# Memory stage: context scaled in place on VectorE and GpSimd, then turned by plain transposes

### Which function is being tuned?

```
phi = cumsum(omega * exp(log_scale) / sqrt(position))
cm_real, cm_imag = x * cos(phi), x * sin(phi)
mem_real, mem_imag = cumsum(cm_real) / position, cumsum(cm_imag) / position
ret_real = mem_real * cos(phi) + mem_imag * sin(phi)
ret_imag = mem_imag * cos(phi) - mem_real * sin(phi)
context = concatenate([cm_real, cm_imag, ret_real, ret_imag])   # 512 per token
h = layernorm(context) * ln_gamma + ln_beta
h = gelu(h @ W1.T + b1) @ W2.T + b2
return x + h
```

### What does the change do?

The diagonal matrices go. VectorE multiplies the context rows of tiles 0 and 1 of a chunk in place by their inverse root, GpSimd those of tiles 2 and 3, behind its `xs`; TensorE then transposes the blocks, after both. VectorE writes the next inverse roots only when GpSimd has read the last ones.

```diff
                 def turn(k, f):
-                    need(pe, S["diag"], k + 1)
+                    need(pe, S["scaled"], 2 * (k + 1))
+                    need(pe, S["scaled_too"], 2 * (k + 1))
                     need(pe, S["turn_kept"], 4 * k + f - 1)
                     for u in range(PER_CHUNK):
-                        last = mm(p_c[:, f % 2, u * D:(u + 1) * D], ctx[:, k % 3, u, f, :],
-                                  diag[:, k % 2, u, :], start=True, stop=True)
+                        last = nc.tensor.transpose(p_c[:, f % 2, u * D:(u + 1) * D],
+                                                   ctx[:, k % 3, u, f, :], ident)
                     last.then_inc(S["turned"], 1)
...
                         tt(by_tile(xs[:, n % 2, :]), by_tile(plus[:]),
                            g.x[:, n * PER_CHUNK:(n + 1) * PER_CHUNK, :], ALU.add
                            ).then_inc(S["xs"], 1)
+                    if inside(n, CHUNKS):
+                        need(pool, S["rinv"], n + 1)
+                        for u in range(2, PER_CHUNK):
+                            row = ctx[:, n % 3, u, :, :].rearrange("p f d -> p (f d)")
+                            nc.gpsimd.tensor_scalar(row, row, rinv[:, u:u + 1], None, ALU.mult
+                                                    ).then_inc(S["scaled_too"], 1)
...
                     if inside(n, CHUNKS):
                         need(dve, S["root"], n + 1)
+                        need(dve, S["scaled_too"], 2 * n)
                         v.reciprocal(rinv[:], root[:]).then_inc(S["rinv"], 1)
                         need(dve, S["rinv"], n + 1)
-                        need(dve, S["turned"], 4 * (n - 1))
-                        v.tensor_tensor(diag[:, n % 2, :, :], each(ident),
-                                        bc(rinv[:].rearrange("p (u o) -> p u o", o=1),
-                                           PARTS, PER_CHUNK, D), ALU.mult).then_inc(S["diag"], 1)
+                        for u in range(2):
+                            row = ctx[:, n % 3, u, :, :].rearrange("p f d -> p (f d)")
+                            v.tensor_scalar(row, row, rinv[:, u:u + 1], None, ALU.mult
+                                            ).then_inc(S["scaled"], 1)
```

More of the change, by code:

```diff
@@ L1470, in memory_block @@
             "half", "square", "spread", "var", "root", "rinv"))
-        diag = m.sb("diag", [PARTS, 2, PER_CHUNK, D])
         ctx_t = m.sb("ctx_t", [PARTS, 4, CTOK])
@@ L1483, in memory_block @@
             "sum_kept", "phi", "turns", "whole", "part", "wave", "cm", "mem", "prod", "ret",
-            "bn", "var_step", "var", "root", "rinv", "diag", "turned", "turn_kept", "mixed",
+            "bn", "var_step", "var", "root", "rinv", "scaled", "scaled_too", "turned", "turn_kept", "mixed",
             "hidden", "gelu", "out", "plus", "xs", "x", "stats")}
```

### Where does the old version spend its time?

One profiled execution on the slowest core, in us unless ns is written; L12 is line 12 of the kernel. 1 busy time (PEld: TensorE's weight loads), 2 busy tenths in 40 slices (PEclk: granted clock), 3 DMA queues, 4 the chain that ended last, 5 costly groups with the idle time before them and its releaser, 6 DMA issues. The chain is left out here.

```text
span 1798.6 us, 44713 instructions
## 1 busy us (share of the span) xinstructions
PE 1507.5 (84%) x16437; PEld 1167.3 (65%) x16437; DVE 1073.6 (60%) x2861; ACT 1045.6 (58%) x2079; POOL 545.5 (30%) x568
## 2 busy tenths in 40 slices
PE   4899959999589993486677766899997799998898
PEld 2588837777467773376676744566764488886676
DVE  4333348888867772233435455998764476766863
ACT  1732258998378874064545553667753566664484
POOL 0000023333045550766775047411110143342000
PEclk9899979999689995587988868999998899999899
DMA  6599977776101112133444211000002212111101
GB/s 223 157 232 243 240 210 222 209 209 188 62 25 29 28 29 77 54 115 101 117 132 122 80 52 46 20 1 1 1 1 56 81 56 61 58 59 28 62 25 71
DMA packets 181308, 169.95 MB, mean 94 GB/s; under 512 B 21409, under 2 KB 165937, under 8 KB 178353
## 3 DMA queue, kind: packets, MB, share of 16 engines
q1 hardware_dynamic: 172978, 151.32, 29.9%
q0 software_dynamic: 8192, 16.79, 3.2%
HBM read 88.81 MB, written 65.09 MB: 86 GB/s over the span
## 5 line engine op out<-in xcount | busy, mean ns | idle before, releaser
L710 POOL TENSOR_TENSOR core_spread<-core_top,g_delta 128x512 bf16<-128x512 bf16 x192 | 200.2, 1043 | 368.6 <-DVE core_top L768 310.5
L755 DVE TRANSPOSE_TENSOR_REDUCE core_top<-core_p_s 128x32 bf16<-128x1024 f32 x192 | 240.0, 1250 | 112.0 <-PE core_p_s L893 109.2
L802 ACT ACTIVATE core_prob<-core_p_s 128x1024 f32<-128x1024 f32 x192 | 196.6, 1024 | 107.2 <-PE core_p_s L861 103.0
L893 PEld LDWEIGHTS core_p_s<-core_qm,core_kst 64*128 64x128 f32 x3072 | 191.0, 191 | 79.8 <-issue 70.5
L893 PE MATMUL core_p_s<-core_qm,core_kst 64*128 64x128 f32 x3072 | 227.7, 289 | 10.2 <-ACT core_qm L829 7.5
L911 PE MATMUL core_p_o<-core_vb,core_prob 128*64 128x36 f32 x6144 | 216.9, 227 | 9.6 <-DVE core_on L788 8.8
L911 PEld LDWEIGHTS core_p_o<-core_vb,core_prob 128*64 128x64 f32 x6144 | 195.5, 138 | 35.8 <-issue 12.4
L819 ACT ACTIVATE core_kst<-attn_kt,g_const 128x256 f32 (+1 forms) x384 | 162.9, 498 | 14.7 <-PEq L483 12.1
L1127 POOL DMA_INDIRECT rows_to_experts<-moe_xn,experts_index x128 | 123.9, 968 | 95.7 <-ACT moe_xn L1251 41.5
L1276 ACT ACTIVATE moe_act_t<-moe_p_h,moe_held 128x128 f32<-128x128 f32 x312 | 97.8, 364 | 85.6 <-PE moe_p_h L1188 84.2
L1188 PE MATMUL moe_p_h<-moe_xtb,moe_held 128*128 128x128 f32 x624 | 109.9, 304 | 42.6 <-issue 35.1
(11 more groups left out here) (242 smaller groups left out, 2822.0 us busy)
## 6 DMA issues: line engine op xcount, KB each, us to landing
bias_scratch<-bias_keep SPq DMA_DIRECT2D x64, 512.0 KB, 7.1
core_bt<-bias_scratch SPq DMA_DIRECT2D x64, 512.0 KB, 5.0
core_vb<-attn_v SPq DMA_DIRECT2D x384, 36.0 KB, 1.9
moe_xb<-rows_to_experts SPq DMA_DIRECT2D x52, 192.0 KB
rows_of_experts<-experts_yb SPq DMA_DIRECT2D x52, 192.0 KB
core_mt<-in_mask SPq DMA_DIRECT2D x64, 128.0 KB
rows_to_experts<-g_zero SPq DMA_DIRECT2D x3, 2496.0 KB, 19.6
g_x<-in_x SPq DMA_DIRECT2D x8, 512.0 KB, 7.5
```

Source lines behind the costliest of these rows:

```text
L710: nc.gpsimd.tensor_tensor(spread[:, par, :, :], bc(top2[:, par, :].rearrange("p (n o) -> p n o", o=1), PARTS, 16, 32), bc(g.delta[:].rearr ...
L755: v.tensor_reduce(top[:, par, :], p_s[:, slot, :, :].rearrange("p g (n c) -> p (g n) c", c=32), AX.X, ALU.max, apply_transpose=True).then_ ...
L802: nc.scalar.activation(prob[:, par, :, :, :, :, :].rearrange("p g b h r i -> p (g b h r i)"), p_s[:, ph % SLOTS, :, :].rearrange("p g c -> ...
L893: last = mm(p_s[:, slot, half, at:at + 2 * SEQ], kst[rows, gs, 2 * sub + b, jh, :], qm[rows, gs, 2 * sub + b, :], start=not mask and at == ...
```

### How fast was the old version?

| what | value |
|---|---|
| time, median of 3 | 1803.1 us |
| the profiled execution | 1800.41 us, span 1798.6 us |
| TensorE busy over the span | 1507.5 us (84%) |
| VectorE, ScalarE, GpSimd busy | 1073.6, 1045.6, 545.5 us |
| turns (L1506): records, from first to last | 512 multiplications, 1081.9 to 1351.1 us |
| 1109 to 1127 us (an early step): TensorE, VectorE, ScalarE, GpSimd busy of 18.00 | 16.09, 16.73, 11.37, 14.40 us |
| 1252 to 1268 us (a late step): the same of 16.00 | 16.00, 12.59, 11.89, 2.53 us |
| granted clock of TensorE in these two | 0.88, 1.00 |

### What did the forecast say?

It took TensorE to bound the memory stage's steady steps, with VectorE, ScalarE and GpSimd setting the order in the first seven. 11 + 8 - 12 = +7 us on 1803 us gave 1810 us, range 1797 to 1822.

### What happened to the run time?

Slower: a run takes 1.2% more time than it did.

The kernel became slower: 1825.98 us median of six runs (1822.45 to 1828.3), against 1803.44 us of the kernel before beside it; the ratio is 1.0123, with a 95% interval of 1.0106 to 1.0139. The profiled execution took 1824.68 us, its span is 1822.9 us.

A forecast was written before the change was run, and what follows sets the result against it.

The forecast's parts named there:

- the start: From the first inverse root to the second: the first turn waits behind GpSimd's fetches and xs, 11 us lost.
- the combine steps: Six VectorE-bound steps: GpSimd's operations hold up VectorE's scaling and combine, about 1.4 us each, 8 us lost.
- the late steps: Eight or nine TensorE-bound steps: plain transposes save 1.8 us a step, at most 16 us, counted as 12 us gained.
- the turn now waiting for GpSimd: Late steps: this wait, with VectorE and ScalarE close behind, lowers the gain from at most 16 us to 12 us.
- GpSimd's scaling was to take about 1 us a row: Two more GpSimd operations just behind the root, about 1 us each, estimated from its 1.26 us addition.

### Why was the prediction right in its direction and wrong in its size?

I forecast 1810 us, within 1797 to 1822; it took 1825.98 us. The sum had three terms, one for each part of the memory stage between VectorE's writes of the inverse roots: 11 us lost at the start (from the first chunk's write to the second's), 8 us lost in the combine steps (the next seven gaps, in which VectorE also combines the expert rows), and 12 us gained in the late steps (the last seven gaps). The first two came out in kind, and in size within about 2 us; the third failed.

The main cause of the outcome is the scaling, which is now work of its own between the inverse root and the turn. With the same transposes and no scaling at all the kernel took 1790.6 us, 11 us below its kernel before. With all four rows scaled on VectorE it took 1812.9 us, 11 us above. With two of the four on GpSimd, as in the change, it was 22.5 us above. So the transposes are a gain, the scaling costs more than they bring, and GpSimd's half is about half of the net loss.

- **The late steps were to gain 12 us.** This step failed: they lost 2.9 us. A turn did fall from 1.05 to 0.60 us, and TensorE's busy time in a late step by 1.4 us (15.77 to 14.36 us), where I had 1.8 us; without scaling the seven late gaps gained 9.1 us. What failed is "the turn now waiting for GpSimd", which I priced, together with VectorE and ScalarE, at 4 us in all (16 less 12). From the inverse root to the turn it took 3.77 us, of which GpSimd's two rows took 3.39 us. The next inverse root hangs on ScalarE's work behind this turn, so the stretch stands in a ring: scaling, turn, TensorE's work up to the running sums, ScalarE's copy, `xn` and root, inverse root, next scaling. The step became 16.04 us, ring-bound, with TensorE busy for 14.36 us of it, where it had been 15.78 us, TensorE-bound. With the rows scaled on VectorE alone it was 15.26 us with GpSimd's addition beside them, and 14.41 us in the one step in which GpSimd was idle beside them.
- **The clock stood in no term of the sum.** In the first late gap TensorE stood idle for 2.70 us ahead of the turn, the granted clock of the gap was 0.90, and it took 17.73 us. With the same work, but only the first chunk's rows moved to VectorE, the gap kept a clock of 1.00 and took 16.04 us. The difference, 1.69 us, is part of the 2.9 us lost. TensorE was idle for 2.70 us in both, so why the clock fell in one alone stays open.
- **GpSimd's scaling was to take about 1 us a row.** I estimated that from its two-input addition of 1.26 us. It took 1.55 us even with VectorE idle (3.10 us for two rows). This mis-sized estimate stands, in part, behind the failed step.
- **The start was to lose 11 us, as the first turn waits behind GpSimd's fetches and its addition `xs`.** It lost 13.2 us, by that mechanism: the turn moved from 1082.07 to 1111.50 us, and `xn` followed its copies. GpSimd's rows were done 3.2 us behind `xs`, where I had put about 2.4 us, and from the turn to `xn` it took 10.0 us, where I had put about 9 us; the granted clock was 0.50 over the first 1.76 us of that. The prediction saw only the first chunk, though. With only this chunk on VectorE the kernel took 1824.1 us, as the same wait came back at the second chunk; with the first four on VectorE it took 1817.5 us, 12 us above its kernel before.
- **The combine steps were to lose 8 us, by collisions of VectorE with GpSimd.** They lost 6.4 us, 1.70 us in a plain step, where I had 1.4 us: 0.62 us for the longer scaling and 1.08 us for a combine held up by GpSimd. The Trainium skill's page "SBUF — State Buffer", section "Who interferes with whom", says that a VectorE instruction with two SBUF inputs contends with a GpSimd instruction that reads SBUF. The trace agrees, with the combine at 3.62 us beside GpSimd's scaling and addition and 2.29 us where neither ran beside it. With all rows on VectorE the step was as long (18.15 us), as GpSimd's addition then ran beside the scaling: four rows took 2.68 us, against 1.68 us with GpSimd idle. No run took that addition away, so how long a combine step would be with no collision at all is not shown.

### What carries over to other kernels?

A scale folded into a multiplication by a diagonal matrix is paid on the engine that has to turn the data anyway; taken out, it becomes a stretch between its factor and its use, and this stretch can cost more than the passes it saves (here 3.4 us against 1.8 us a step). Before work moves to an engine that looks idle, look at its order: what stands ahead of the new work in its queue at the first use, and whether the new work closes a ring from one step to the next. When a wait is removed at one place, look whether the same queue shows it again at the next. And where a change gives TensorE idle time, read the granted clock behind it: here one late gap in seven ran at 0.90, and it was 1.69 us longer for it.

### What did the runs show of the hardware that was not expected?

GpSimd's multiplication of 128x512 float32 by one number per partition took 1.55 us with VectorE idle, longer than its addition of two such tensors at 1.26 us; VectorE did two such multiplications in 0.99 us beside GpSimd's fetches. The Trainium skill's page "GPSIMD Engine Reference", section "4.1 Engine selection", calls one-input work on GpSimd "roughly line-rate". This trace does not agree for this operation: GpSimd took three times as long as VectorE, and the measurement decides.

VectorE's multiplication, with one tensor as its input, was held up by GpSimd as well: four of them took 1.68 us with GpSimd idle and 2.69 us with a GpSimd addition of 1.53 us beside them.
